# Eight-core macaron layer: TensorE's stationary tensors begin at multiples of 512 bytes

## The chip, the cores and the metric

The kernel runs on all eight cores of one Trainium2 chip. Every core runs the same program on its own rows, and no core waits for another. The metric is the device time of the slowest core, in microseconds; a run of a kernel gives one such time, and kernels are compared by medians.

## The reference

The input x has 4 batch entries of 1024 tokens with 128 features. It goes through a feed-forward block, an attention block and the same feed-forward block again:

```python
x = x + 0.5 * ffn(layernorm(x))
x = x + attn(layernorm(x))
x = x + 0.5 * ffn(layernorm(x))

def ffn(x):                       # k0, k1, k2 are booleans, read as +1 and -1
    h = concatenate([x, -x], -1)
    h = relu(s0 * (h @ sign(k0))) * 2        # 256 -> 512
    h = relu(s1 * (h @ sign(k1))) * 2        # 512 -> 512
    return s2 * (h @ sign(k2))               # 512 -> 128

def attn(x):
    q, k, v = x @ Wq.T + bq, x @ Wk.T + bk, x @ Wv.T + bv
    qk = q @ k.T
    theta = 0.5 + 0.2 * sigmoid(qk) + 0.15 * tanh(qk) + 0.1 * relu(qk)
    return (softmax(theta) @ v) @ Wo.T + bo
```

## The kernel before

Core 2b+h computes the output rows of half h of batch entry b. It holds both halves of the entry (keys and values need all 1024 tokens), so the first feed-forward block is computed on 1024 tokens, as four groups of 256, and the second on its own 512, as groups 4 and 5. Every engine has its own list of instructions, written out by hand; semaphores tie them together. There is no scheduler and no pool: each SBUF tensor is one allocation, held to the end.

A matrix product of the feed-forward block is computed as two float32r products, of a high part and a low part of the activation (`part` is HI or LO). Layers 0 and 1 give the hidden features on the partitions: the weights are the stationary operand, loaded into the array by a LDWEIGHTS ahead of each matmul, and 256 tokens of the activations (`xn_t`, `h1`) are streamed. Layer 2 of groups 0 to 4 does the same with `w2` and `h2`. All of them go through one helper, so they all have line L1017:

```python
def layer_1(g, steps):
    def products(p, t, part):
        for i, z in enumerate(halves(Z2_BANK[g][p])):
            yield z, w1[:, t, 2 * p + i, :], h1[:, slot(g), part, t, :]
    run_steps(steps, products, z2_ps)

last = nc.tensor.matmul(out_ap, lhs, rhs, start=..., stop=...)   # in run_steps, L1017: lhs stationary
```

The names of a matmul in the profile stand in the order "streamed, stationary": `bank<-h,w` streams `h1` or `h2` against `w0`, `w1` or `w2`. Digits at a name's end are left out there. Scores (`key_t,query_t`, 512 columns, also L1017) stream the keys against loaded queries, and the last group's layer 2 is turned around (`w,h`, L1017 too): there `h2` is loaded and `w2` streamed, 128 columns. Transposes (L985, L1053, L1058, L1078) load the tile that is transposed and stream the identity `ident`; values (L1062) stream `w_val`; the weighted sums (L1083) load `p_t` and stream `value`.

Tensors are placed one behind another in the order in which they are declared, each from the next multiple of 32 bytes of its partition. The 512-byte rest of an address is what the change speaks of. In the built program of before these are:

| tensor | used by TensorE as | begins at byte | rest after 512 | rest after 64 |
|---|---|---|---|---|
| x_sb | stationary in transposes | 16512 | 128 | 0 |
| w_raw | stationary in one transpose | 24192 | 128 | 0 |
| w0, w1, w2 | stationary (w2 also streamed) | 27360, 29408, 37600 | 224 | 32 |
| w_query | stationary | 41760 | 288 | 32 |
| w_val, ident | streamed | 42784, 43296 | 288 | 32 |
| centre | stationary, 4 matmuls | 43808 | 288 | 32 |
| ffn_t, xn | stationary in transposes | 44704, 50848 | 160 | 32 |
| xn_t, h1, key_t | streamed | 54944, 63136, 128672 | 160 | 32 |
| h2 | streamed; stationary in group 5 | 95904 | 160 | 32 |
| query_t, terms, p_t | stationary | 145120, 149216, 198368 | 224 | 32 |

A stationary tile is 128 columns of 4 bytes, 512 bytes of a partition, so every tile of a tensor has the rest of the tensor's start. A streamed tile of 256 columns is 1024 bytes.

Of the kernel before, what the change touches and what calls it, by code (L numbers as in the profile page):

```python
# [7 lines left out]
F32 = mybir.dt.float32  # L8
F32R = mybir.dt.float32r
BF16 = mybir.dt.bfloat16  # L10
# [2 lines left out]

P = 128
EPS = 1e-5
K_SIGMOID, K_TANH, K_RELU = 0.2, 0.15, 0.1
HI, LO = 0, 1
START, DONE = 1, 2
# [75 lines left out]
def macaron_kernel(nc, x, w, b, bo, k0, k1, k2, s, out):  # L94
    CHUNKS, CH, D = x.shape
# [3 lines left out]
    T1, T2 = F1 // P, F2 // P  # L99
# [12 lines left out]
    TILES = [range(2 * u, 2 * u + 2) for u in (0, 1, 2, 3, 0, 1)]  # L112

    with ExitStack() as ctx:
        def sb(name, shape, dt=F32):
            return ctx.enter_context(nc.sbuf_tensor(name, shape, dt))

        def sem(name):
            return ctx.enter_context(nc.semaphore(name))

        x_sb = sb("x_sb", [P, 2 * NJ, D])
        k0_u8 = sb("k0_u8", [P, 2, F1], U8)
        k1_u8 = sb("k1_u8", [P, T1, F2], U8)
        k2_u8 = sb("k2_u8", [P, T2, D], U8)
        w_raw = sb("w_raw", [P, 4, D])
# [3 lines left out]
        s_col = sb("s_col", [P, 3])  # L129
        bo_wide = sb("bo_wide", [P, D])  # L130

        w0 = sb("w0", [P, T1, P], F32R)
        w1 = sb("w1", [P, T1, T2, P], F32R)
        w2 = sb("w2", [P, T2, D], F32R)
        w_sum = sb("w_sum", [P, 3, 1])
        w_shift = sb("w_shift", [P, 3, 1])
        w_bias = sb("w_bias", [P, 3, D])
        wo_t = sb("wo_t", [P, D])
        w_query = sb("w_query", [P, 2, D], F32R)
        w_val = sb("w_val", [P, D])  # L140
        ident = sb("ident", [P, P])
        centre = sb("centre", [P, 2, P], BF16)
        zeros = sb("zeros", [P, P], BF16)
        eps_mhalf = sb("eps_mhalf", [P, 2, NJ])
        half_sign = sb("half_sign", [P, 2])
        mag = sb("mag", [P, 3])
# [164 lines left out]
        def _(pool):  # L311
            def constants():
# [7 lines left out]
                                        channel_multiplier=1).then_inc(centre_done, 1)  # L320
                nc.gpsimd.memset(eps_mhalf[:, 0, :], EPS).then_inc(const_step, 1)
                nc.gpsimd.memset(eps_mhalf[:, 1, :], -0.5).then_inc(const_step, 1)
# [1077 lines left out]
```

## Time and profile before

| | us |
|---|---|
| median of 2 runs | 72.49 (72.27 and 72.71) |
| the profiled execution's own time | 72.85 |
| its span, slowest core (core 3) | 70.6 |
| spans of the eight cores | 69.2 to 70.6 |

The span runs from the first to the last instruction of a core; the 2.2 us between it and the time of that execution lie around it. All numbers of the rows below are of this one execution, and of core 3 where no other core is named.

### The profile page before, as it was taken

Reading aid. Unit: us, or ns where it says so; the run is one execution under the profiler, and the core shown is the slowest. Engines: PE = TensorE matmul, PEld = TensorE weight load, DVE = VectorE, ACT = ScalarE, POOL = GpSimd, SP = SyncE. Lnnn points to the kernel's source line nnn. Section 1 sums busy time; section 2 is a strip of 40 time slices with the busy share of each in tenths; the row PEclk is TensorE's granted clock in tenths of the full one; section 3 lists DMA queues with packets and bytes.
Section 4 is the critical chain, followed back from the end, with each engine's and each line's share of the span. In section 5 each row is a group of like instructions: output and inputs, shape, how many; then the busy total and the mean of one; then the engine's idle time right before and its main releaser. Section 6 shows DMA issues by size and latency. Waiting matters only on the chain.

```text
span 70.6 us, 1375 instructions; the slowest of 8 cores (69.2 to 70.6 us)
## 1 busy us (share of the span) xinstructions
PE 66.1 (94%) x506; PEld 61.8 (88%) x506; DVE 54.1 (77%) x164; ACT 37.6 (53%) x85; POOL 13.5 (19%) x43
## 2 busy tenths in 40 slices
PE   4999999999999999999998899979999999999950
PEld 4969999999999999998885779967899999999940
DVE  1059739974767779999999999899999966691660
ACT  0722537533563561298388869968786804914400
POOL 5403000288810013540050000000000000281000
PEclk9999999999999999999999999999999999999999
DMA  0858500000000000000000000000000000000003
GB/s 3 240 104 232 158 6 0 9 0 0 0 0 0 0 5 9 0 0 0 0 5 0 0 0 0 0 0 9 0 0 0 0 0 0 0 0 9 0 15 134
DMA packets 2248, 1.66 MB, mean 23 GB/s; under 512 B 322, under 2 KB 2114, under 8 KB 2242
## 3 DMA queue, kind: packets, MB, share of 16 engines
q1 hardware_dynamic: 1826, 1.31, 7.0%
q10 hardware_dynamic: 416, 0.26, 1.2%
q8 instruction: 4, 0.07, 0.3%
q14 instruction: 2, 0.02, 0.1%
HBM read 1.31 MB, written 0.26 MB: 22 GB/s over the span
## 4 chain that ended last, share of the span: by engine, by line
PE 80%; DVE 12%; ACT 2%; issue 2%
PE bank L1017 56%; PE bank L1083 6%; PE bank L1078 4%; PE bank L1089 4%; PE bank L985 3%; DVE terms L705 3%; DVE terms L715 2%; PE bank L1058 2%; DVE x_sb L667 2%; PE bank L996 1%; PE bank L1053 1%; DVE terms L710 1%; DVE xn L690 1%; ACT p_t L447 1%; DVE x_sb L674 1%
## 5 line engine op out<-in xcount | busy, mean ns | idle before, releaser
L1017 PE MATMUL bank<-h,w 128*128 128x256 f32 x232 | 31.7, 285 | 0.0
L1017 PEld LDWEIGHTS bank<-h,w 128*128 128x128 f32 x232 | 28.7, 189 | 0.3
L656 DVE SCALAR_TENSOR_TENSOR h<-bank,h 128x512 fp32r<-128x512 f32 x24 | 16.0, 687 | 6.3 <-ACT h L411 6.3
L411 ACT ACTIVATE h<-bank 128x512 fp32r<-128x512 f32 x24 | 13.7, 598 | 9.3 <-PE bank L1017 8.6
L1017 PE MATMUL bank<-xn_t,w 128*128 128x256 f32 x48 | 9.6, 332 | 0.0
L1083 PE MATMUL bank<-value,p_t 128*128 128x130 f32 x64 | 8.6, 277 | 0.1
L1017 PE MATMUL bank<-key_t,query_t 128*128 128x512 f32 x24 | 8.3, 433 | 0.2 <-ACT key_t L424 0.2
L1083 PEld LDWEIGHTS bank<-value,p_t 128*128 128x128 f32 x64 | 7.9, 191 | 0.4 <-ACT p_t L447 0.3
L1017 PEld LDWEIGHTS bank<-xn_t,w 128*128 128x128 f32 x48 | 8.1, 231 | 0.1
L344 POOL TENSOR_TENSOR token_scale<-mean_var,eps_mhalf 128x2 f32<-128x2 f32 x6 | 1.2, 195 | 31.6 <-DVE mean_var L685 31.6
L680 DVE BATCH_NORM_STATS2 stats<-x_sb 128x6 f32<-128x128 f32 x20 | 4.8, 281 | 2.5 <-DMA x_sb<-x_dram 2.5
L406 ACT ACTIVATE xn_t<-bank 128x256 fp32r<-128x256 f32 x6 | 2.3, 383 | 8.1 <-PE bank L985 8.1
L710 DVE SCALAR_TENSOR_TENSOR terms<-terms,row_max,tanh_h 128x512 f32<-128x512 f32 x8 | 5.9, 748 | 0.0
L447 ACT ACTIVATE p_t<-bank 128x512 f32<-128x512 f32 x8 | 4.9, 609 | 1.6 <-PE bank L1078 1.6
L715 DVE SCALAR_TENSOR_TENSOR terms<-tanh_f,terms 128x512 f32<-128x512 f32 x8 | 5.4, 689 | 0.0
L1078 PE MATMUL bank<-ident,terms 128*128 128x128 f32 x32 | 4.9, 277 | 0.4 <-DVE terms L715 0.4
L443 ACT ACTIVATE tanh_f<-bank 128x512 f32<-128x512 f32 x8 | 4.7, 605 | 0.7 <-DVE terms L705 0.7
L1017 PEld LDWEIGHTS bank<-key_t,query_t 128*128 128x128 f32 x24 | 4.1, 189 | 1.1 <-ACT key_t L424 0.6
L1078 PEld LDWEIGHTS bank<-ident,terms 128*128 128x128 f32 x32 | 3.7, 140 | 1.4 <-DVE terms L715 1.0
L439 ACT ACTIVATE tanh_h<-bank 128x512 f32<-128x512 f32 x8 | 4.7, 621 | 0.1
L347 POOL TENSOR_TENSOR token_scale<-token_scale,eps_mhalf 128x2 f32<-128x2 f32 x6 | 4.2, 704 | 0.5
L1089 PE MATMUL bank<-zeros 128*128 128x128 bf16 x27 | 3.3, 310 | 1.0 <-DVE zeros L608 1.0
(81 smaller groups left out, 79.7 us busy)
## 6 DMA issues: line engine op xcount, KB each, us to landing
k_u<-k_dram ACTq DMA_DIRECT2D x2, 128.0 KB, 2.8
x_sb<-x_dram SPq DMA_DIRECT2D x2, 128.0 KB, 2.8
x_sb<-x_dram SPq DMA_DIRECT2D x1, 256.0 KB, 5.6
w_raw<-w_dram SPq DMA_DIRECT2D x1, 256.0 KB, 6.0
out_dram<-x_sb SPq DMA_DIRECT2D x2, 128.0 KB, 1.7
k_u<-k_dram SPq DMA_DIRECT2D x1, 128.0 KB, 5.2
k_u<-k_dram SPq DMA_DIRECT2D x1, 64.0 KB, 5.3
bo_wide<-bo_dram SPq DMA_DIRECT2D x1, 64.0 KB, 5.1
```

The lines of the kernel that those rows point to most:

```text
L411: nc.scalar.activation(out_ap, z, ACT.Relu).then_inc(done, 1)
L439: nc.scalar.activation(tanh_h[:, h, j, :], score_ps(h, j), ACT.Tanh, scale=0.5).then_inc(tanh_half_done, 1)
L443: nc.scalar.activation(tanh_f[:, h, j, :], score_ps(h, j), ACT.Tanh).then_inc(tanh_full_done, 1)
L447: nc.scalar.activation(p_t[:, h, j, :], theta_ps(h, j), ACT.Exp, scale=K_RELU).then_inc(exps_done, 1)
L656: nc.vector.scalar_tensor_tensor(out_ap, z, 0.0, high.bitcast(F32), ALU.max, ALU.subtract).then_inc(done, 1)
L680: last = nc.vector.bn_stats(stats[:, ln, j, :], x_sb[:, j, :])
L710: nc.vector.scalar_tensor_tensor(terms[:, h, j, :], terms[:, h, j, :], row_max[:, h, j:j + 1], tanh_h[:, h, j, :], ALU.subtract, ALU.add). ...
L715: nc.vector.scalar_tensor_tensor(terms[:, h, j, :], tanh_f[:, h, j, :], K_TANH / (K_SIGMOID / 2), terms[:, h, j, :], ALU.mult, ALU.add).th ...
L1017: last = nc.tensor.matmul(out_ap, lhs, rhs, start=(n == 0 and bool(at & START)), stop=(n == len(made) - 1 and bool(at & DONE)), skip_group ...
L1078: last = nc.tensor.transpose(theta_ps(h, j)[:, cols], terms[:, h, j, cols], ident[:])
L1083: last = nc.tensor.matmul(att_ps(h, j), p_t[:, h, j, t * P:(t + 1) * P], value[:, h * NJ + t, :], start=(t == 0), stop=(t == NJ - 1))
L1089: nc.tensor.matmul(bank[b_][:, 0:P], zeros[:], zeros[:], start=True, stop=True)
```

## The change

Seven tensors are declared with an alignment of 512 bytes in place of 32: `w0`, `w1`, `w2`, `w_query`, `w_val`, `ident` and `centre`; a tensor `pad` of 32 bytes that nothing uses follows `zeros`. No instruction is added, removed or moved on any engine; only addresses differ.

```diff
+LINE = 512
...
-        def sb(name, shape, dt=F32):
-            return ctx.enter_context(nc.sbuf_tensor(name, shape, dt))
+        def sb(name, shape, dt=F32, align=32):
+            return ctx.enter_context(nc.sbuf_tensor(name, shape, dt, align_bytes=align))
...
-        w0 = sb("w0", [P, T1, P], F32R)
-        w1 = sb("w1", [P, T1, T2, P], F32R)
-        w2 = sb("w2", [P, T2, D], F32R)
+        w0 = sb("w0", [P, T1, P], F32R, align=LINE)
+        w1 = sb("w1", [P, T1, T2, P], F32R, align=LINE)
+        w2 = sb("w2", [P, T2, D], F32R, align=LINE)
...
-        w_query = sb("w_query", [P, 2, D], F32R)
-        w_val = sb("w_val", [P, D])
-        ident = sb("ident", [P, P])
-        centre = sb("centre", [P, 2, P], BF16)
+        w_query = sb("w_query", [P, 2, D], F32R, align=LINE)
+        w_val = sb("w_val", [P, D], align=LINE)
+        ident = sb("ident", [P, P], align=LINE)
+        centre = sb("centre", [P, 2, P], BF16, align=LINE)
         zeros = sb("zeros", [P, P], BF16)
+        pad = sb("pad", [P, 8])
```

In the built program `w0`, `w1` and `w2` then begin at 27648, 29696 and 37888, `w_query` at 42496, `w_val` at 43520, `ident` at 44032 and `centre` at 44544, each a multiple of 512. Everything declared after `pad`, which is every activation, lies 768 bytes higher than before: `h1` begins at 63904, rest 416 after 512, and still rest 32 after 64 (768 is three times 256, so the rest after 256 stays too). What is declared ahead of `w0` stays where it was.

## Rows read from the trace of the kernel before

**Rows 1.** The profile's page: span, busy shares, and the chain that ended last.
```profile
span 70.6 us, 1375 instructions; the slowest of 8 cores (69.2 to 70.6 us)
...
PE 66.1 (94%) x506; PEld 61.8 (88%) x506; DVE 54.1 (77%) x164; ACT 37.6 (53%) x85; POOL 13.5 (19%) x43
...
PE 80%; DVE 12%; ACT 2%; issue 2%
```

**Rows 2.** Busy time of each engine in three stretches, then granted clock, DMA.
```profile
10.00:33.00 23.00, 23.00 (x199) 22.63 (x198) 18.66 (x61) 12.29 (x28) 7.95 (x19) 1.00 0.01 2
33.00:52.00 19.00, 17.97 (x122) 15.14 (x122) 18.70 (x53) 14.92 (x37) 0.88 (x2) 1.00 0.00 1
52.00:66.00 14.00, 14.00 (x120) 13.91 (x119) 10.35 (x33) 6.89 (x17) 2.33 (x6) 1.00 0.00 1
```

**Rows 3.** Matmuls by shape from 10 to 66 us: busy us, mean ns.
```profile
L1017 PE MATMUL bank<-h,w 128*128 128x256 f32 x231 | 31.5, 285 | 0.0
...
L1017 PE MATMUL bank<-xn_t,w 128*128 128x256 f32 x34 | 5.9, 289 | 0.0
...
L1017 PE MATMUL bank<-key_t,w_query 128*128 128x256 f32 x6 | 1.5, 280 | 0.0
```

**Rows 4.** The chain in order of time: start us, us, engine, line, count.
```profile
7.06 2.56 PE bank L1017 x12
...
11.83 12.01 PE bank L1017 x104
...
25.92 2.74 PE bank L1017 x24
...
29.60 1.63 PE bank L1017 x14
...
40.53 1.42 PE bank L1017 x6
...
51.39 0.44 PE bank L1078 x4
...
58.90 8.07 PE bank L1017 x68
```

**Rows 5.** TensorE in order of time, core 3, 12 to 21 us.
```profile
15.55 5.38 PE L1017 MATMUL bank<-h,w 128*128 128x256 f32 x46
20.76 0.39 PE L1017 MATMUL bank<-xn_t,w 128*128 128x256 f32 x2
```

**Rows 6.** The same place of the program on core 1.
```profile
15.20 5.58 PE L1017 MATMUL bank<-h,w 128*128 128x256 f32 x46
20.62 0.40 PE L1017 MATMUL bank<-xn_t,w 128*128 128x256 f32 x2
```

**Rows 7.** TensorE in order of time, core 3, 62 to 66 us.
```profile
61.78 3.81 PE L1017 MATMUL bank<-h,w 128*128 128x256 f32 x31
65.43 0.34 PE L1017 MATMUL bank<-w,h 128*128 128x128 f32 x2
```

**Rows 8.** TensorE in order of time, core 3, 33.3 to 40 us.
```profile
34.06 0.87 PE L1017 MATMUL bank<-key_t,query_t 128*128 128x512 f32 x3
34.77 0.38 PE L1062 MATMUL bank<-w_val,key_f 128*128 128x128 f32 x2
```

**Rows 9.** TensorE's loads in order of time, core 3, last microseconds.
```profile
66.95 0.97 PEld L1017 LDWEIGHTS bank<-w,h 128*128 128x128 f32 x8
```

**Rows 10.** TensorE's loads by shape from 10 to 66 us: busy us, mean ns.
```profile
L1017 PEld LDWEIGHTS bank<-h,w 128*128 128x128 f32 x232 | 28.7, 189 | 0.3
...
L1078 PEld LDWEIGHTS bank<-ident,terms 128*128 128x128 f32 x32 | 3.7, 140 | 1.4 <-DVE terms L715 1.0
...
L1058 PEld LDWEIGHTS bank<-ident,xn 128*128 128x128 f32 x8 | 0.9, 140 | 0.7 <-DVE xn L690 0.6
...
L985 PEld LDWEIGHTS bank<-ident,x_sb 128*128 128x128 f32 x6 | 0.8, 139 | 0.0
...
L1003 PEld LDWEIGHTS bank<-ident,w_raw 128*128 128x128 f32 x1 | 0.1, 140 | 0.0
```

## The prediction, made before the changed kernel ran

> **What bounds the kernel now.** I read the page first, then the stretches, then the spacing of single matmuls. The page says TensorE: matmuls are busy 94% of the 70.6 us span and 80% of the chain that ended last is theirs [rows 1]. A busy share of pipelined matmuls proves little, so the next view is the one by stretches [rows 2]. From 10 to 33 us and from 52 to 66 us TensorE has no idle time at all (23.00 of 23.00 and 14.00 of 14.00), while VectorE and ScalarE have some. Between them, from 33 to 52 us, VectorE is busy 18.70 of 19.00 us, TensorE has 1 us of gaps and the chain changes between engines. So in 37 us of the span a nanosecond saved at each matmul is saved at the end, and in the 19 us of attention little is.
>
> What fills those 37 us is one shape: 231 + 34 + 6 = 271 matmuls with 256 streamed columns, each with a load of its own [rows 3]. Their mean duration of 285 ns is of no use, as they overlap; the pitch from one start to the next is what counts. On core 3, 46 of them start at 15.55 us and the next one at 20.76: 5.21 / 46 = 113.3 ns [rows 5]. At the same place of the program core 1 needs 5.42 / 46 = 117.8 ns [rows 6], and core 3 itself has (65.43 - 61.78) / 31 = 117.7 ns late in the span [rows 7]. So there are **two levels, 113.3 and 117.8 ns**, for the same instructions, addresses and granted clock (1.00, that is 2.4 GHz [rows 2]); which one a stretch has isn't fixed by the addresses alone, since all cores have the same. Over the chain's four long pieces the mean is (12.01 + 2.74 + 1.63 + 8.07) / (104 + 24 + 14 + 68) = 116.4 ns [rows 4].
>
> 256 columns at 2.4 GHz are 106.7 ns. Early in the span, where the same matmuls stand 2.56 / 12 = 213.3 ns apart [rows 4], they take exactly twice that and nothing on top. So some 7 to 11 ns of each of the 271 pairs are lost, and the question of this change is whether the address of the loaded tile loses them.
>
> **The change part by part.** No instruction, wait or queue changes; the addresses of loads in the three weight tensors, of the query weights and of the streamed identity and `w_val` do. There are three terms.
>
> First, the **loads of w0, w1, w2 and w_query**. Two observations say that they don't set the pitch. (a) A stream of loads that nothing else covers is seen at the end, where eight loads of `h2` go with only 128 streamed columns each: (0.97 - 0.19) / 7 = 111.4 ns [rows 9]. That is below both levels, so a load alone would let the pairs run 2 to 6 ns faster than they do. (b) The scores stream 512 columns for one load, so their load is over half-way. If a load cost its pair 7 or 11 ns, a score would be 7 or 11 ns over its 213.3 ns of columns. It stands (34.77 - 34.06) / 3 = 237 ns from the next, and six others take 1.42 / 6 = 237 ns [rows 8, 4]: some 23 ns over, twice the loss of 256 columns. The loss **grows with the streamed columns**, not with the number of loads. It belongs to the stream, and the streamed activations keep their rest after 64 and after 256 bytes.
>
> (c) The trace holds loads of both kinds of start. `x_sb` and `w_raw` begin at a multiple of 128 bytes, `terms` and `xn` 32 bytes past a multiple of 64; their loads for transposes last 139 and 140 ns against 140 and 140 [rows 10]. (That `terms` is the loaded one there and the identity the streamed one is seen from the load's waiting for VectorE's `terms`.) No load in the trace starts at a multiple of 512, so this excludes a cost of the 64-byte rest only, and matmul ends are modelled in part. I take nothing for this term. From below it is bounded by the fall of all pairs to the pitch of the columns, 271 x (116.4 - 106.7) = 2.6 us gained; from above by a loss of the size seen between the two levels, priced below as a rival.
>
> Rows and rule can be set side by side here. The Trainium skill, "SBUF — State Buffer", section Specifications (TRN2), says that SBUF is read in cachelines of 16 bytes. Offsets of 224 and 288 bytes are multiples of 16 already, so by that rule a load reads as many lines before as after, and the change brings nothing; the sum by rows (a) to (c) comes out the same way.
>
> Second, the **streamed identity and w_val**, which move to multiples of 512 although they are no loads here. Four transposes take 0.44 us, 110 ns each [rows 4], against 106.7 for the pace of the pairs. If all of that went for the some 60 transposes of 128 columns, it would be 0.2 us, and most of them stand in the middle stretch that VectorE fills. I take 0.
>
> Third, **which level a stretch falls into**. The two levels persist over 40 matmuls and change after a stall, so they look like a phase between load and stream, and new addresses may deal the phases anew. All pairs at 113.3 ns would give 271 x (116.4 - 113.3) = 0.8 us, all at 117.8 ns would cost 271 x (117.8 - 116.4) = 0.4 us. I expect a new mixture of the same two, and take 0 with these ends.
>
> The sum is 0 for the profiled execution of 72.85 us (70.6 of span and 2.2 around it). That one lies 0.4 us above the median of 72.49, so the forecast is made against the median: **72.4 us**, with 71.7 to 72.9 as the forecast's own range.
>
> **The rivals.**
>
> *The load's start costs the pair its loss (faster).* Load and stream read SBUF at the same time for nearly the whole pair: 189 ns of load [rows 10] in a chain of 113 to 118 ns pitches. If the 7 to 11 ns are a collision between a load that begins inside a block and the stream, a load that begins on a block's boundary is free of it. The pairs then fall at least to the uncovered loads' 111.4 ns, 271 x 5.0 = 1.4 us and 71.1 us, and at most to 106.7 ns, 2.6 us and 69.9 us; I put it between at **70.5 us**. For it: two levels for the same addresses need some interplay, and the load is the only other reader that keeps TensorE's rhythm. Against it: the 512-column scores lose twice as much with one load.
> The Trainium skill, "TensorE: Matmul & The Clock Gate", section Back-to-back issue gap, gives 262 cycles, 109.2 ns, for 256 columns; reaching that would be 271 x 7.2 = 2.0 us, an estimate from that page, and would end at 70.5 us as well.
>
> *A worse phase (slower).* The offset between a loaded tile and a streamed one is 64 bytes modulo 512 now (224 less 160) and will be 96 (512 less 416), so modulo 64 the two no longer agree. If the levels come from which blocks the two readers touch at the same moment, a third level may come up, in all pairs of layers 0 to 2. The step from the low to the high level is 4.4 ns; one more puts the pairs at 122.2 ns, 271 x 5.8 = 1.6 us, **74.1 us**. It passes 2% (1.45 us, about what a measurement of this kernel can tell from no change) from 5.4 ns a pair on. For it speaks only that the levels exist; against it, that neither core shows a stretch above 118 ns where nothing waits.
>
> *The change doesn't do what it says.* It does for the loads: the built program has `w1` at 29696, 58 times 512. It says that streamed operands stay, and the identity and `w_val` don't; that is the second term, at most 0.2 us.
>
> **How the numbers follow.** No change, with whatever mixture of the two levels, gets 0.62: rows (a), (b) and (c) all point to the stream. The faster rival gets 0.25, since none of the rows has a start at 512 and the loss of 7 to 11 ns has no other explanation in the trace. The slower one gets 0.13. The range reaches from 70.5 us, the middle of the faster rival, to 73.4 us, which takes in the forecast's own range and the milder half-step of the slower one; below it lies half of 0.25, above it most of 0.13 but not all. Faster by over 2% (below 71.04 us) 0.24, within 2% 0.64, slower 0.12.
>
> **What would show it.** In the profile of the changed kernel, the 46 matmuls in a row should still start 113.3 or 117.8 ns apart, on each core one or the other, and scores some 235 ns apart. A pitch below 111.4 ns there refutes (a) as a bound and says that the load's start sets the loads' own pace; check it at the uncovered loads of `h2`, which keep their rest and should stay at 111.4. Pairs at 109 ns with scores still at 235 would refute (b). A pitch above 118 ns in a stretch without waits would be the worse phase. The transposes' loads should stay at 140 ns. The prediction is wrong if a boundary of 512 bytes, which no operand of this kernel starts at, matters to a load where one of 64 doesn't.

## The result: under one per cent slower, with both levels of the pitch replaced

The changed kernel takes 73.48 us (median of 27 runs) where the kernel before took 73.16 us in the same rounds (26 runs): a ratio of 1.0078, 95% interval 1.0041 to 1.0114. That ratio, some 0.6 us, is taken over the runs in the faster of two states alone and so differs from the quotient of the two medians over all runs (1.0044, 0.3 us), and the profiled executions of e9 and e13 below were in the slower state, so that of them only the pitches are used. The median of before that stands ahead of the prediction, 72.49, was that of two runs; over 26 runs the same kernel has 73.16.

The page of the profile after reads as before: the same instructions, the same shares, and a chain that is TensorE's for 80% (first lines of the page and of its part on the chain).

```profile
span 71.3 us, 1375 instructions; the slowest of 8 cores (69.1 to 71.3 us)
...
PE 66.7 (94%) x506; PEld 62.4 (88%) x506; DVE 54.0 (76%) x164; ACT 37.7 (53%) x85; POOL 13.5 (19%) x43
...
PE 80%; DVE 12%; ACT 2%; issue 2%
```

The slowest core is core 1 now. The chain in order of time of the kernel after (start us, us, what) answers to [rows 4]:

```profile
7.18 2.71 PE bank L1019 x12
...
12.08 12.36 PE bank L1019 x104
...
26.52 2.85 PE bank L1019 x24
...
30.30 1.65 PE bank L1019 x14
...
41.21 1.42 PE bank L1019 x6
...
52.08 0.44 PE bank L1080 x4
...
59.58 8.07 PE bank L1019 x68
```

Read piece by piece, it says where the span's 0.7 us went. The long stretch starts 0.25 us later (12.08 for 11.83), and most of that is the start of the work on this core and not its pairs: its first layer-1 matmul starts at 10.29 us, where that of core 3 before started at 10.08. From core to core that start lies between 8.7 and 10.1 us after the core's first instruction in this execution of before, and between 8.1 and 10.3 us in that of after. Then the 104 matmuls take 12.36 us for 12.01, the 24 take 2.85 for 2.74, the 14 take 1.65 for 1.63: some 0.5 us, all of it in pairs of loads and 256-column matmuls. The attention's pieces are the same (1.42 for six scores, 0.44 for four transposes), and so are the last 68, because core 3 already ran those at the high level before [rows 7].

The pitch shows it directly. TensorE in order of time in the kernel after, core 3 and then core 1, at the place of [rows 5, 6]:

```profile
15.19 5.62 PE L1019 MATMUL bank<-h,w 128*128 128x256 f32 x46
20.65 0.40 PE L1019 MATMUL bank<-xn_t,w 128*128 128x256 f32 x2
```

```profile
15.96 5.62 PE L1019 MATMUL bank<-h,w 128*128 128x256 f32 x46
21.42 0.40 PE L1019 MATMUL bank<-xn_t,w 128*128 128x256 f32 x2
```

Both need 5.46 / 46 = 118.7 ns from start to start, and so do all eight cores there; 113.3 ns has vanished. A "level" is a mean: in this row single pairs stand 115 to 122 ns apart, in a cycle of five that repeats, while at 113.3 every pair stands 113 or 114 ns from the next. Late in the span, on core 1, the pitch is another one, (66.11 - 62.23) / 33 = 117.6 ns (six of the eight cores have 117.4 there and two 118.6, by the starts of all their pairs after the last stall):

```profile
62.23 4.04 PE L1019 MATMUL bank<-h,w 128*128 128x256 f32 x33
66.11 0.34 PE L1019 MATMUL bank<-w,h 128*128 128x128 f32 x2
```

Put over all eight cores (the starts of all 256-column float32r matmuls after 9.7 us that stand under 130 ns from the next, some 240 on each core), the mean pitch was 115.98 ns before and is 118.35 ns after. What lies around the pairs did not move. Scores start (35.45 - 34.76) / 3 = 230 ns apart, and single scores that wait for nothing stand 226 to 255 ns apart in both kernels; the eight loads at the end, which nothing else covers, take 0.97 us as before [rows 8, 9]; and loads still last 189 ns for the weights and 140 for transposes [rows 10] (time order of TensorE and of its loads, then loads by shape):

```profile
34.76 0.86 PE L1019 MATMUL bank<-key_t,query_t 128*128 128x512 f32 x3
35.45 0.39 PE L1064 MATMUL bank<-w_val,key_f 128*128 128x128 f32 x2
```

```profile
67.62 0.97 PEld L1019 LDWEIGHTS bank<-w,h 128*128 128x128 f32 x8
```

```profile
L1019 PEld LDWEIGHTS bank<-h,w 128*128 128x128 f32 x232 | 29.2, 189 | 0.2
...
L1080 PEld LDWEIGHTS bank<-ident,terms 128*128 128x128 f32 x32 | 3.7, 140 | 1.4 <-DVE terms L717 1.0
...
L987 PEld LDWEIGHTS bank<-ident,x_sb 128*128 128x128 f32 x6 | 0.8, 140 | 0.0
```

### The profile page after: what moved, and what is told of

It is laid out like the page before. It is cut to its first block, busy times and chain, and to the rows that moved or that the text cites. A ratio compares the mean times of both kernels' runs of the same rounds, so it can differ in the third digit from the quotient of the medians.

```text
span 71.3 us, 1375 instructions; the slowest of 8 cores (69.1 to 71.3 us)
## 1 busy us (share of the span) xinstructions
PE 66.7 (94%) x506; PEld 62.4 (88%) x506; DVE 54.0 (76%) x164; ACT 37.7 (53%) x85; POOL 13.5 (19%) x43
## 4 chain that ended last, share of the span: by engine, by line
PE 80%; DVE 12%; ACT 2%; issue 2%
PE bank L1019 56%; PE bank L1085 6%; PE bank L1080 4%; PE bank L1091 4%; PE bank L987 3%; DVE terms L707 3%; DVE terms L717 2%; PE bank L1060 2%; DVE x_sb L669 2%; PE bank L998 1%; DVE terms L712 1%; PE bank L1055 1%; DVE xn L692 1%; ACT p_t L449 1%; DVE x_sb L676 1%
## 5 line engine op out<-in xcount | busy, mean ns | idle before, releaser
L1019 PEld LDWEIGHTS bank<-h,w 128*128 128x128 f32 x232 | 29.2, 189 | 0.2
```

Of the source, the lines that this page charges most:

```text
L1019: last = nc.tensor.matmul(out_ap, lhs, rhs, start=(n == 0 and bool(at & START)), stop=(n == len(made) - 1 and bool(at & DONE)), skip_group ...
```

## The experiments: whose address is it?

All fourteen kernels differ from the kernel before or after in pads and alignments alone. "Offset" is the start of the loaded weights less the start of the streamed activations, as a remainder after division by 256 bytes: 64 before (224 less 160), 96 after (0 less 416). Each run's pitch is shown at the same 46 matmuls, as the row of the 46 and the row that follows; the difference of their starts over 46 is the pitch. e5 to e8, e11 and e12 ran once each, so only their pitch counts; the ratios of the others compare several runs (six of e3, twelve of each other one).

**e1, everything at multiples of 64.** The pad of the changed kernel is left out.

```diff
-        pad = sb("pad", [P, 8])
```

> Edit: the changed kernel without its 32-byte pad, so loaded weights begin at multiples of 512 and the streamed activations 32 bytes lower, at multiples of 64 (rest 384 after 512). In the changed kernel's trace the pitch of the 256-column pairs is 117.3 or 118.7 ns in long stretches, mean over the cores 118.3, where before had 113.3 or 117.8, mean 116.0. Theory A, the start of the loaded tile alone sets the levels: levels stay 117.3 and 118.7, ratio to before 1.008. Theory B, what counts is whether loaded and streamed tile have the same rest after 64: levels return to 113.3 and 117.8, mean 116, ratio 1.00. Theory C, a stream that begins inside a block of 64 bytes reads one block more (17 in place of 16, and 17/16 of 106.7 is 113.3): pitch falls to 107 to 111 ns, ratio 0.97 to 0.98.

```profile
15.28 5.62 PE L1018 MATMUL bank<-h,w 128*128 128x256 f32 x46
20.73 0.40 PE L1018 MATMUL bank<-xn_t,w 128*128 128x256 f32 x2
```

5.45 / 46 = 118.5 ns on core 3, mean of all cores 118.64; ratio to before 1.0046 (1.000 to 1.009). Theories B and C fall: aligning both sides to 64 gives neither the old levels nor the pace of the columns. A is not what was measured either, as 117.3 doesn't occur.

**e2, only the streams at multiples of 64.**

```diff
         zeros = sb("zeros", [P, P], BF16)
+        pad = sb("pad", [P, 8])
```

> Edit: the kernel before with only a 32-byte pad behind the zeros, so the loaded weights keep rest 32 after 64 and the streamed activations move to rest 0. Theory A (loaded tile alone): 113.3 and 117.8 ns, mean 116, ratio 1.00. Theory B (same rest or not): the two differ, so 117.3 and 118.7 ns, mean 118.3, ratio 1.008. Theory C (the stream's own blocks): 107 to 111 ns, ratio 0.97 to 0.98.

```profile
14.84 5.61 PE L1018 MATMUL bank<-h,w 128*128 128x256 f32 x46
20.29 0.39 PE L1018 MATMUL bank<-xn_t,w 128*128 128x256 f32 x2
```

5.45 / 46 = 118.5 ns, and one level on all cores: mean 118.30, ratio 1.0048 (1.000 to 1.0095). **This decides against A**: the weights stand where they stood, and 113.3 is gone all the same.

**e3, the weights at a multiple of 64 that is none of 128.**

```diff
+        pad_w = sb("pad_w", [P, 24])
         w0 = sb("w0", [P, T1, P], F32R)
...
         zeros = sb("zeros", [P, P], BF16)
+        pad = sb("pad", [P, 8])
```

> Edit: the kernel before with a 96-byte pad ahead of w0 and a 32-byte pad behind the zeros; loaded weights then begin at rest 320 after 512, a multiple of 64 but not of 128 or 512, and the activations keep rest 32 after 64. If the boundary of 512 bytes did it: levels as before, 113.3 and 117.8, ratio 1.00. If the rest after 64 does it (theories A and B alike): 117.3 and 118.7 ns, mean 118.3, ratio 1.008.

```profile
13.84 5.61 PE L1019 MATMUL bank<-h,w 128*128 128x256 f32 x46
19.28 0.40 PE L1019 MATMUL bank<-xn_t,w 128*128 128x256 f32 x2
```

5.44 / 46 = 118.3 ns, mean 118.26, ratio 1.0115 (1.006 to 1.017). The boundary of 512 isn't needed for the loss. The new hint is the agreement with e2: different starts on both sides, the same single level, and the same offset of 32.

**e4, the change without w0, w1 and w2.**

```diff
-        w0 = sb("w0", [P, T1, P], F32R, align=LINE)
+        w0 = sb("w0", [P, T1, P], F32R)
...
```

> Edit: the change with w0, w1 and w2 left at 32 bytes; w_query, w_val, identity and centring matrix begin at multiples of 512 and the activations have rest 416 after 512, as in the changed kernel. If the loads of the three feed-forward weights are the cause: 113.3 and 117.8 ns, mean 116, ratio 1.00. If the identity's or w_val's move, or the activations' rest of 416 after 512 does it: the changed kernel's levels or ratio 1.008.

Core 0, and then core 3:

```profile
13.65 5.38 PE L1019 MATMUL bank<-h,w 128*128 128x256 f32 x46
18.87 0.39 PE L1019 MATMUL bank<-xn_t,w 128*128 128x256 f32 x2
```

```profile
14.50 5.58 PE L1019 MATMUL bank<-h,w 128*128 128x256 f32 x46
19.92 0.40 PE L1019 MATMUL bank<-xn_t,w 128*128 128x256 f32 x2
```

113.5 and 117.8 ns, the old two levels; mean 116.00. In the pitch, the identity, `w_val`, `w_query` and the activations' rest of 416 after 512 play no part; the three weight tensors against their streams do. It also excludes that the stream's start alone decides, since the changed kernel has the same rest of 416. The ratio is 0.9943 (0.990 to 0.998), though the pitch is that of before to 0.02 ns; what those 0.4 us are, or whether they are the spread of the starts, stays open.

After these four the theory was formed anew. **Theory D: the offset between loaded and streamed start sets the levels.** The next runs move the streams alone, by a gap ahead of `xn_t` in the kernel before (56 elements in e5 as shown; 32, 16, 60, 24 and 40 in e6, e7, e8, e11 and e12; in e8 `xn_t`, `h1` and `h2` may begin at multiples of 16):

```diff
+        gap = sb("gap", [P, 56])
         xn_t = sb("xn_t", [P, 4, 2, PAIR], F32R)
```

> Edit: the kernel before with a gap of 224 bytes ahead of xn_t, nothing else; weights keep rest 224 after 512, the activations get rest 384. Start of the loaded tile less start of the streamed one is then 96 after 256, as in the changed kernel (0 less 160), where it is 64 in the kernel before. Theory D, the offset between the two after 256 sets the levels (offsets 32 gave 118.2 ns twice with different starts): the changed kernel's two levels, 117.3 and 118.7 ns, mean 118.3. Theory E, only a start of the loaded tile at rest 224 together with a stream at rest 32 after 64 is good: some other pitch, and by the start of the loaded tile alone 113.3 and 117.8.

> Edit: the kernel before with a gap of 128 bytes ahead of xn_t; offset 192 after 256, which is 64 after 128 and 0 after 64. Theory D with a period of 128 bytes: 113.3 and 117.8 ns, mean 116. Theory D with a period of 256 or more: another pitch, as offset 128 gave 118.7.

> Edit: the kernel before with a gap of 64 bytes ahead of xn_t; loaded and streamed tiles then have the same rest after 512, offset 0. If the period is 64 bytes: 113.3 and 117.8 ns, mean 116. If it is 128: 118.7 ns as in the run with offset 128. If it is 256: a level of its own, which theory D doesn't give.

> Edit: the kernel before with a gap of 240 bytes ahead of xn_t, and xn_t, h1, h2 allowed to begin at multiples of 16; the offset is 80 after 256, 16 above the one of before. If only the rest after 32 counts: 113.3 and 117.8 ns as before. If offsets count in finer steps: a pitch between those of 64 and 96, or a better one.

Core 3 of e5, e6, e7 and e8, in that order:

```profile
15.05 5.62 PE L1018 MATMUL bank<-h,w 128*128 128x256 f32 x46
20.51 0.40 PE L1018 MATMUL bank<-xn_t,w 128*128 128x256 f32 x2
```

```profile
14.43 5.58 PE L1018 MATMUL bank<-h,w 128*128 128x256 f32 x46
19.85 0.40 PE L1018 MATMUL bank<-xn_t,w 128*128 128x256 f32 x2
```

```profile
14.79 5.68 PE L1018 MATMUL bank<-h,w 128*128 128x256 f32 x46
20.31 0.40 PE L1018 MATMUL bank<-xn_t,w 128*128 128x256 f32 x2
```

```profile
14.20 5.65 PE L1018 MATMUL bank<-h,w 128*128 128x256 f32 x46
19.68 0.40 PE L1018 MATMUL bank<-xn_t,w 128*128 128x256 f32 x2
```

118.7, 117.8, 120.0 and 119.1 ns. e5 makes the changed kernel's pitch with the weights where they were before (mean 118.57; 117.3 and 118.7 as expected, and 120.0 on one core). e6 has the two levels of before, but 21 of its 24 long stretches are on the high one, where before had 9 of 24: mean 117.53. e7, equal rests, is among the worst at 119.54, and e8 shows that 16 bytes up from the best offset cost 3 ns, which was neither of the outcomes expected: it lies above offset 96 as well.

**e9 and e10, the good offset at other addresses**, and e11 and e12, which ask for the period. e9 is the changed kernel with the first edit, e10 the kernel before with the second:

```diff
-        pad = sb("pad", [P, 8])
+        pad = sb("pad", [P, 16])
```
```diff
+        pad_w = sb("pad_w", [P, 24])
         w0 = sb("w0", [P, T1, P], F32R)
```

> Edit: the changed kernel with a pad of 64 bytes in place of 32, so the weights keep their multiples of 512 and the activations begin at rest 448 after 512: the offset (loaded start less streamed start) is 64 after 256 again, as in the kernel before. Theory D, the offset sets the levels: 113.3 and 117.8 ns, mean 116, ratio to before 1.00, though every loaded tile is at a multiple of 512. Theory A, the boundary of the loaded tile: 117.3 to 118.7 ns, ratio 1.008.

> Edit: the kernel before with 96 bytes of pad ahead of w0, so weights (rest 320 after 512, as in the run e3) and activations (rest 256) move by the same amount; the offset stays 64. Theory D: 113.3 and 117.8 ns, mean 116, ratio 1.00, where the same weights' addresses with activations 32 bytes higher gave 118.2 in e3. Theory A: 118.2 ns and ratio 1.01 as in e3.

> Edit: the kernel before with a gap of 96 bytes ahead of xn_t; offset 224 after 256, 96 after 128. Theory D with a period of 128 bytes: the levels of offset 96, 117.3, 118.7 and 120.0 ns, mean 118.4. With a period of 256: a level of its own.

> Edit: the kernel before with a gap of 160 bytes ahead of xn_t; offset 160 after 256, 32 after 128. Theory D with a period of 128 bytes: the single level of offset 32, 118.2 ns, mean 118.3. With a period of 256: a level of its own.

Core 3 of e9, e10, e11 and e12:

```profile
15.83 5.38 PE L1019 MATMUL bank<-h,w 128*128 128x256 f32 x46
21.04 0.39 PE L1019 MATMUL bank<-xn_t,w 128*128 128x256 f32 x2
```

```profile
14.21 5.38 PE L1018 MATMUL bank<-h,w 128*128 128x256 f32 x46
19.43 0.39 PE L1018 MATMUL bank<-xn_t,w 128*128 128x256 f32 x2
```

```profile
15.79 5.53 PE L1018 MATMUL bank<-h,w 128*128 128x256 f32 x46
21.15 0.40 PE L1018 MATMUL bank<-xn_t,w 128*128 128x256 f32 x2
```

```profile
15.00 5.68 PE L1018 MATMUL bank<-h,w 128*128 128x256 f32 x46
20.51 0.40 PE L1018 MATMUL bank<-xn_t,w 128*128 128x256 f32 x2
```

**e9 is the decisive one**: every weight tile at a multiple of 512, as in the change, and the streams 32 bytes further, and 113.3 ns is back (5.21 / 46; other cores have 117.8; mean 115.41), ratio to before 0.998 (0.992 to 1.004). e10 has the same weights' addresses as e3 and streams 32 bytes lower: 113.5 ns here, mean 115.75, ratio 1.002 (0.996 to 1.007) where e3 had 118.26 and 1.0115. e11 with 116.5 (mean 117.05) is unlike offset 96, and e12 with 119.8 (mean 119.70) unlike offset 32, so the period is not 128 bytes; e4, whose offset is 320 after 512, has the levels of 64, so 256 fits.

**e13, the good offset for layer 1 alone, and e14, offset 48.** e14 is the kernel before with a gap of 4 elements and `xn_t`, `h1`, `h2` at multiples of 16; e13 is the changed kernel with

```diff
+        gap_1 = sb("gap_1", [P, 8])
         h1 = sb("h1", [P, 4, 2, T1, PAIR], F32R)
+        gap_2 = sb("gap_2", [P, 56])
         h2 = sb("h2", [P, 4, 2, T2, PAIR], F32R)
```

> Edit: the changed kernel with a gap of 32 bytes ahead of h1 and one of 224 ahead of h2: the streams of layer 1 (192 of the 280 pairs) have offset 64 after 256, those of layers 0 and 2 keep 96. Theory D per pair: in stretches of layer 1 alone 113.3 or 117.8 ns, in the others 117.3 to 118.7; mean about (192 x 115.9 + 88 x 118.4) / 280 = 116.7, ratio to before 1.002. If a good stretch needs the offset everywhere: mean above 118 and ratio 1.008.

> Edit: the kernel before with a gap of 16 bytes ahead of xn_t, and xn_t, h1, h2 allowed to begin at multiples of 16; offset 48 after 256. If offsets act in steps of 32, like 32 or 64: mean 118.3 or 116. If a start of the stream off a multiple of 32 costs by itself, as at offset 80: 119.1 ns, ratio 1.01. A better offset than 64 would show a mean below 115.4 and a ratio below 0.995.

Late in e13's span, core 3, where layer 1 runs with no other; and the 46 of e14, core 3:

```profile
60.74 3.92 PE L1021 MATMUL bank<-h,w 128*128 128x256 f32 x33
64.49 0.33 PE L1021 MATMUL bank<-w,h 128*128 128x128 f32 x2
```

```profile
15.54 5.64 PE L1018 MATMUL bank<-h,w 128*128 128x256 f32 x46
21.01 0.41 PE L1018 MATMUL bank<-xn_t,w 128*128 128x256 f32 x2
```

3.75 / 33 = 113.6 ns in e13 there, and the mean over everything is 116.57 where 116.7 was expected, which fits an offset that acts on each pair by itself. Ratio 1.003 (0.9985 to 1.007). e14 has 118.9 ns, mean 118.87, ratio 1.004 (0.999 to 1.008): no better place 16 bytes below either. Since e8 and e14 are also the only two whose streams start off a multiple of 32, a cost of such a start by itself isn't separated from their offsets.

Together, by offset (mean pitch of all cores in ns, and, in one execution each, the mean over the eight cores of the time from a core's first layer-1 matmul to the end of its last instruction, which leaves out the spread of the starts):

| offset after 256 | mean pitch | us from there | kernels |
|---|---|---|---|
| 64 | 115.4 to 116.0 | 60.6 | before, e4, e10 (e9: pitch only) |
| 224 | 117.05 | 60.8 | e11 |
| 192 | 117.53 | 60.9 | e6 |
| 32 | 118.26 and 118.30 | 61.0 and 61.1 | e3, e2 |
| 96 | 118.35 and 118.57 | 61.0 and 61.1 | after, e5 |
| 128 | 118.64 | 61.1 | e1 |
| 48 | 118.87 | 61.2 | e14 |
| 80 | 119.13 | 61.2 | e8 |
| 0 | 119.54 | 61.2 | e7 |
| 160 | 119.70 | 61.3 | e12 |

The time follows the pitch: from 64 to 160, 3.7 ns make 0.7 us, some 0.2 us for each ns, that is three quarters of 271 pairs. For the change this gives 0.4 us. No offset tried has a lower mean pitch than 64, which the kernel before has by chance; the four kernels with 64 differ by how many of their stretches are on the low level.

Early in the span one more thing can be read. On some cores the first twelve pairs stand 213.3 ns apart, the pace of 256 columns at 1.2 GHz, whatever the offset: core 3 of before (offset 64) and core 7 of e7 (offset 0) both need 2.71 us from the start of the twelve to the next row.

```profile
6.71 2.91 PE L1017 MATMUL bank<-xn_t,w 128*128 128x256 f32 x12
9.42 0.58 PE L985 MATMUL bank<-ident,x_sb 128*128 128x128 f32 x2
```

```profile
6.91 2.91 PE L1018 MATMUL bank<-xn_t,w 128*128 128x256 f32 x12
9.62 0.63 PE L986 MATMUL bank<-ident,x_sb 128*128 128x128 f32 x2
```

So at that pace neither the loss nor its dependence on the offset shows; later in the span these two kernels have 113.3 to 117.8 and 120.0 ns.

## Why the prediction was wrong

**The step that failed is the third term**, "which level a stretch falls into". It took the two levels as given, expected "a new mixture of the same two", and bounded the mean from 0.8 us gained to 0.4 us lost. The levels themselves were what the change replaced: 113.3 and 117.8 became 117.3 and 118.7, and the mean rose by 2.4 ns to 118.35, above the term's upper end of 117.8. That is 271 x 2.4 = 0.6 us by the prediction's own sum, against some 0.5 us in the pieces of the chain and 0.3 to 0.6 us in the runs. The observation was in hand (two levels at the same addresses, so a phase between two readers), and the inference stopped half-way: what two readers do to each other can depend on where they begin relative to each other.

**The worse phase** named that offset, with the right numbers (64 to 96) and the right sign. By the prediction's own sign, a pitch above 118 ns in a stretch without waits, the 118.7 ns are this rival. It got 0.13, was priced at one more level step, 122.2 ns, and the pitch went less than half as far; its guess that equal rests after 64 are what is good was refuted by e1 and e7, which agree there and are bad.

**The first term's argument (b) proved less than it was used for.** The loss does grow with the streamed columns, and the scores' 230 to 237 ns did not move. But keys and queries move together in the change and in every run, so the scores' own offset stayed at 64 and they test nothing here; and the bulk of the loss belonging to the stream doesn't exclude that a few ns of it depend on the load. What (a) says of a load alone held: no long stretch of any kernel came under 113 ns, and the uncovered loads of `h2` stayed at 0.97 us for eight in every kernel, though the change took their offset to the streamed `w2` from 192 to 160. It only bounds how fast the pairs can be and doesn't tell what slows them above that. Argument (c) held and was beside the point, as it compared load durations, and the 189 ns of the weights' loads did not change either while the pitch did.

**The rule on cachelines of 16 bytes.** The Trainium skill, "SBUF — State Buffer", section Specifications (TRN2), states that SBUF has cachelines of 16 bytes; that nothing changes, since all starts are on a line already, was the prediction's inference from it. Here the measurement decides otherwise: starts that are all multiples of 32 make mean pitches from 115.4 to 119.7 ns. The same page, section A bandwidth-pool intuition that's wrong (but worth ruling out), gives TensorE a second, independent read port for loads. In these runs the pitch depends on where load and stream begin relative to each other all the same.

**The second term** (identity and `w_val`) was rightly nothing: e4 moves them and keeps the pitch, and four transposes still take 0.44 us. **The faster rival** fell with e1, e2 and e9: no start, aligned or not, brings the pairs to 111.4 or 109 ns. The 109.2 ns that the prediction set beside it from the Trainium skill, "TensorE: Matmul & The Clock Gate", section Back-to-back issue gap, are given there for single matmuls, with no load counted in.

**The range** ended at 73.4, and the median of 73.48 lies above it. Two parts make that: the change's own slowdown, and a base of 72.49 from two runs that lay 0.67 us under the same kernel's median of 26 (the prediction's sum of nothing gives that 72.49; the 72.4 written lies 0.1 lower without a reason). Two runs of a kernel whose cores reach layer 1 up to 1.4 and 2.2 us apart in two executions can't carry a range of tenths. Part of that spread is the clock and not the arrival of the inputs: the slowest core, core 3 before and core 1 after, is in both executions the one on which the trace's records of a granted clock of 1.00 begin last, at 9.83 and 9.97 us against 3.7 to 8.4 us on the others (the page counts the time ahead of the first record as 1.00), and which runs its twelve early pairs at the lower pace. Within 2%, with 0.64 the likeliest, is what was measured, but for its size alone: the prediction expected no change, and there was one.

Two things stay open. Why an offset of 64 is good, whether a collision of reads in SBUF or something ahead of it, no run shows; the offset was varied and nothing behind it was seen. And what puts one stretch on the low level and the next on the high one, at the same addresses, was not tried.

## What to carry to other kernels

An alignment is a difference as much as an address: where one engine reads two tensors at once, moving one of them changes its distance to the other, so test a set of pads before a rule of "start at a multiple of". Read the pitch from start to start over a long row of matmuls, on all cores; it showed a change of 2% cleanly in one execution, where the slowest core's time needed 27 runs to show one of under 1%. And before a small effect is forecast in microseconds, look at how far two runs of the same kernel can lie apart.

## What the runs showed of the hardware

For streams of 256 float32r columns (1024 bytes) against loads of 128 (512 bytes), all at multiples of 16, the pitch of long stretches at a granted clock of 1.00 is 113.3 to 120.0 ns, where the columns alone would take 106.7. Its mean over the cores goes with the loaded tile's start less the streamed tile's start, as a remainder after 256 bytes: the eight kernels that share one of three offsets at different addresses (two at 32, four at 64, two at 96) agree to within 0.6 ns. A stretch can hold its pitch for 80 matmuls and more, with different values on different cores of one run. Between the best and the worst offset the mean differs by 4.3 ns; 6.6 ns over the columns stayed in every kernel, at whatever address. Where the pairs run at the pace of the lower clock, 213.3 ns apart, no loss is seen, at offset 64 or at 0.
